# Moving fifteen comparison masks from VectorE to GpSimd in a streamed graph aggregation

## The chip, the cores and the metric

The kernel runs on the eight cores of one Trainium2 chip. Each core does the same program on its own 512 rows of the result and no core waits for another. The time is the device time in microseconds (us) of the slowest core; smaller is better. In the profile PE is TensorE's matmuls, PEld its weight loads, DVE is VectorE, ACT is ScalarE, POOL is GpSimd and SP is SyncE; a q behind a name is that engine's sequencer.

## The reference, cut to what matters

```python
def gnn(cur, inc0):                       # cur 4096 x 256, inc0 4096 x 4096, fp32
    head = (inc0 > 0).astype(inc0.dtype)  # the mask
    head = head / maximum(sqrt(sum(head * head, axis=-1, keepdims=True)), 1e-12)
    inc = inc0 + head
    return (inc @ cur) / sum(inc, axis=-1, keepdims=True)

x = x + gnn(layernorm(x), adj)
x = x + ffn(layernorm(x))   # eight experts of 256 x 256, gates by softmax, threshold and weights
```

## The kernel before

A core owns four groups of 128 rows. Its columns of `adj` come transposed, so that a block of 128 rows of `x` is contracted at a time; there are 32 blocks. The products keep fp32 accuracy with two rounded parts: ScalarE copies a tile into `adj_hi` (rounded), VectorE subtracts to get `adj_lo`; the same for the normalised `x` (`xn_hi`, `xn_lo`). For groups 0 to 2 a third factor, `mask` (1.0 where `adj` > 0), is multiplied too: five matmuls for each block and group. The last group, `JOINED`, has its mask folded into `adj` and needs three.

The work comes in 19 steps. Steps 0 to 10 are the streamed chunks: each brings blocks of `x` and, for groups 0 and 1 together, of `adj`: two blocks (512 columns of `adj`) in steps 0 to 5, four blocks (1024 columns) in steps 6 to 10. Steps 11 to 14 are group 2 and steps 15 to 18 group 3, eight blocks (1024 columns) each; their `x` is there already. TensorE goes through the steps in order, and before step s it waits for `adj_lo_ready`, `mask_ready` (up to step 14) and, in the chunks, `xn_lo_ready`.

The normalisation of a chunk k of `x` goes round three engines. VectorE takes its statistics (`statistics_x`, L636); GpSimd makes the reciprocal deviation with two tiny instructions, a multiply-add (L426) and a power (L428); ScalarE scales the blocks in place (`scale_x`, L492) and copies them to `xn_hi` (L494); VectorE subtracts (`low_x`, L640). The order on each engine is written out by hand in ticks. VectorE's tick k was: mask of chunk k (L647), `low(k)` (`adj_lo`, L654), statistics of chunk k + 2, `low_x(k)`. ScalarE's was: scale and round chunk k, then `high(k + 1)` (`adj_hi`, L483). Steps 11 to 14 have their masks at ticks -1, -1, 5 and 5 of the same list.

SP issues all loads in order. The ring of `x` holds 16 blocks, so from chunk 7 on a load of `x` waits for an earlier `low_x` (L369), and the `adj` load behind it in the queue waits with it. The ring of `adj_in` holds 24 units of 256 columns; from step 9 on a load waits for an earlier `adj_lo` and an earlier mask (L362, L363). The rings of `adj_hi`, `adj_lo` and `mask` hold 12 units and are freed by `step_done`.

After the chunks GpSimd fills `rows` (L440, L443), then makes inverse norms (L448, L451) and the deviations of the second normalisation (L457, L460).

Of the kernel before, what the change touches and what calls it, by code (L numbers as in the profile page):

```python
# [11 lines left out]
ALU = mybir.AluOpType  # L12
# [24 lines left out]
RING = 12  # L37
# [14 lines left out]
X_CHUNKS = len(STEPS)  # L52
# [16 lines left out]
def steps_to_free(s, units):  # L69

    return min(n for n in range(s + 1) if FIRST_UNIT[n] >= FIRST_UNIT[s + 1] - units)
# [8 lines left out]
JOINED_STEP = X_CHUNKS + (JOINED - SHARED) * J // LATE_BLOCKS  # L80
# [42 lines left out]
def build_program():  # L123
    nc = bass.Bass("TRN2", target_bir_lowering=False)
# [11 lines left out]
    with ExitStack() as ctx:  # L136
# [13 lines left out]
        mask = sb("mask", [P, RING * UNIT], F32R)  # L150
# [72 lines left out]
        adj_landed = [sem(f"adj_landed{s}") for s in range(len(STEPS))]  # L223
# [19 lines left out]
        mask_ready = sem("mask_ready")  # L243
        adj_lo_ready = sem("adj_lo_ready")
        step_done = sem("step_done")
# [51 lines left out]
        def dev_steps(k):  # L297
            return DEV_STEPS * k

        def arrived(s):  # L300
            return adj_in[:, place(s, ADJ_RING)]

        def in_ring(t, s):
            return t[:, place(s, RING)]
# [31 lines left out]
        def groups_of(b):  # L336
            return slice(BATCHES[b][0], BATCHES[b][-1] + 1)
# [68 lines left out]
        @block.gpsimd  # L406
        def _(pool):
            nc.gpsimd.memset(minus_half[:, :], -0.5).then_inc(const_step, 1)
            nc.gpsimd.memset(ones[:, :], 1.0).then_inc(const_step, 1)
            nc.gpsimd.memset(ones_16[:, :], 1.0).then_inc(const_step, 1)  # L410
            nc.gpsimd.memset(sign_bias[:, :], -2.0 ** -120).then_inc(const_step, 1)
            nc.gpsimd.memset(ident[:, :], 0.0).then_inc(const_step, 1)
            pool.wait_ge(const_step, CONSTS - 1)
            nc.gpsimd.affine_select(out=ident[:, :], in_=ident[:, :], compare_op=ALU.not_equal, fill=1.0,
                                    base=0, pattern=[[-1, P]], channel_multiplier=1).then_inc(const_step, 1)
            nc.gpsimd.memset(gate_raw[:, :, :], 0.0).then_inc(gate_zeroed, 1)
            nc.gpsimd.memset(xn_hi[:, :, D:DX].bitcast(F32), 1.0).then_inc(ones_ready, 1)
            nc.gpsimd.memset(b_in[:, :], 0.0).then_inc(b_zeroed, 1)


            for t in range(FIRST_TICK, 0):
                k = t - FIRST_TICK
                b = blocks_of(k)
                done = dev_steps(k)
                pool.wait_ge(stats0_done, row_pairs_of(k).stop)
                nc.gpsimd.tensor_scalar(rstd0[:, b], stats0[:, b, 2], 1 / D, LN_EPS, ALU.mult, ALU.add).then_inc(dev0_step, 1)  # L426
                pool.wait_ge(dev0_step, done + 1)
                nc.gpsimd.tensor_tensor(rstd0[:, b], rstd0[:, b], minus_half[:, b], ALU.pow).then_inc(dev0_step, 1)  # L428
                if t == B_LOW_AT:

                    part = b_parts[B_LOW:B_ROWS, :]
                    pool.wait_ge(b_hi_ready, 1)

                    pool.wait_ge(dev0_step, dev_steps(k + 1))
                    nc.gpsimd.tensor_tensor(part, b_in[B_LOW:B_ROWS, :], part.bitcast(F32), ALU.subtract
                                            ).then_inc(b_parts_ready, 1)

                    pool.wait_ge(b_parts_ready, 1)

            nc.gpsimd.memset(rows[:, :, :], 0.0).then_inc(b_rows_step, 1)  # L440
            for i, row in enumerate((0, B_LOW)):
                pool.wait_ge(b_rows_step, i + 1)
                nc.gpsimd.affine_select(out=rows[:, :, :], in_=rows[:, :, :], compare_op=ALU.not_equal, fill=1.0, base=-row,  # L443
                                        pattern=[[-1, PAIRS], [0, P]], channel_multiplier=1).then_inc(b_rows_step, 1)

            def inverse_norms(groups, bounded):

                nc.gpsimd.tensor_scalar(count_least[:, groups], count[:, groups], NORM_EPS ** 2, None, ALU.max  # L448
                                        ).then_inc(count_bounded, 1)
                pool.wait_ge(count_bounded, bounded)  # L450
                return nc.gpsimd.tensor_tensor(inv_norm[:, groups], count_least[:, groups],  # L451
                                               minus_half[:, 0:groups.stop - groups.start], ALU.pow)

            def inverse_deviations(b):
                groups = groups_of(b)
                pool.wait_ge(var_ready, groups.stop)
                nc.gpsimd.tensor_scalar(rstd[:, groups], mean_var[:, groups, 1], LN_EPS, None, ALU.add  # L457
                                        ).then_inc(eps_added, 1)
                pool.wait_ge(eps_added, b + 1)
                nc.gpsimd.tensor_tensor(rstd[:, groups], rstd[:, groups], minus_half[:, groups], ALU.pow  # L460
                                        ).then_inc(rstd_ready, 1)

            pool.wait_ge(count_ready, groups_of(0).stop)
            inverse_norms(groups_of(0), 1).then_inc(inverse_ready, 1)
            inverse_deviations(0)
            pool.wait_ge(count_joined_ready, 1)
            inverse_norms(slice(JOINED, G), 2).then_inc(inverse_joined_ready, 1)
            pool.wait_ge(count_ready, groups_of(1).stop)
            inverse_norms(groups_of(1), 3).then_inc(inverse_ready, 1)
            inverse_deviations(1)  # L470
            inverse_deviations(2)
# [159 lines left out]
        def _(dve):  # L631
# [6 lines left out]
            def low_x(k):  # L638
                dve.wait_ge(xn_hi_ready, k + 1)
                nc.vector.tensor_tensor(x_rows(xn_lo, k), x_chunk(k), x_rows(xn_hi, k).bitcast(F32), ALU.subtract  # L640
                                        ).then_inc(xn_lo_ready, 1)

            def masks(s):
                dve.wait_ge(adj_landed[s], 16)
                if steps_to_free(s, RING):
                    dve.wait_ge(step_done, steps_to_free(s, RING))
                nc.vector.tensor_scalar(in_ring(mask, s), arrived(s), 0.0, None, ALU.is_gt).then_inc(mask_ready, 1)  # L647

            def low(s):

# [212 lines left out]
            for t in range(FIRST_TICK, TICKS):  # L863
                if t < 0:
                    k = t - FIRST_TICK
                    masks(k)
                    low(k)
                    if k == 0:
                        statistics_x(1)
                        low_x(0)  # L870
                    if k + 2 < X_CHUNKS:
                        statistics_x(k + 2)
                    if k > 0:
                        low_x(k)
                if t == GATE_SPLIT_AT:
                    gate_low()
                for b in range(len(BATCHES)):
                    if 0 <= t - DRAIN_AT[b] < len(drain_stages):
                        drain_stages[t - DRAIN_AT[b]](b)
                    if t == NORMAL_AT[b]:  # L880
                        normalise(b)
                        shifts(b)
                    if t == TURN_AT[b]:
                        turn_low(b)
                    if t == GATE_AT[b]:
                        top(b)
                    if 0 <= t - WEIGH_AT[b] < len(weigh_stages):
                        weigh_stages[t - WEIGH_AT[b]](b)
                if t == INVERSE_AT:
                    inverse_joined()  # L890
                if t in JOIN_AT:
                    first = JOINED_STEP + 2 * JOIN_AT.index(t)
                    join((first, first + 1))
                for i, at in enumerate(LOW_AT):
                    if t == at:
                        if X_CHUNKS + i < JOINED_STEP:
                            masks(X_CHUNKS + i)
                        low(X_CHUNKS + i)
                for k, at in enumerate(SPLIT_AT):
                    if t == at:  # L900
                        w_low(k)
                for i, at in enumerate(COMBINE_AT):
                    if t == at:
                        if i < PAIRS:
                            combine_both(SHARED * i)
                        elif i < len(COMBINE_AT) - 1:
                            combine(i - PAIRS + MANY)
                        else:
                            combine_last(len(EXPERTS) - 1)
                if t == FINISH_AT:  # L910
                    finish(MANY + PAIRS - 1)
# [171 lines left out]
```

## Time and profile before

| what | value |
|---|---|
| runs | 116.65, 116.71 and 117.49 us, median 116.71 us |
| profiled execution | 117.61 us; span of its slowest core (core 0) 116.1 us; 1.5 us lie around the span |
| spans of the eight cores | 114.3 to 116.1 us |
| busy in the span of core 0 | PE 107.6, PEld 97.7, DVE 88.8, ACT 59.5, POOL 31.2 us |
| chain that ended last | PE 67%, DMA 12%, DVE 6%, issue 5%, ACT 5% |

A span runs from the first to the last instruction of a core. The chain is followed back from the last instruction to what released each piece of work.

### The profile page before, as it was taken

How to read it: one execution, taken by the hardware profiler on the slowest of the kernel's cores; microseconds unless marked ns; L12 is line 12 of the kernel's file. 1: busy time of each engine (PE TensorE's matmuls, PEld its weight loads, DVE VectorE, ACT ScalarE, POOL GpSimd, SP SyncE). 2: the span in 40 equal slices, each digit the busy share in tenths (PEclk: the TensorE clock that was granted, in tenths of full speed). 3: DMA queues.
4: the chain of work that ended last, by engine and by line, in shares of the span. 5: the costliest groups of instructions: out<-in, count | busy, mean ns of one | idle time of the engine just before them, and what ended most of it. 6: DMA issues, size and time to landing. Idle time of an engine off the chain costs nothing.

```text
span 116.1 us, 2405 instructions; the slowest of 8 cores (114.3 to 116.1 us)
## 1 busy us (share of the span) xinstructions
PE 107.6 (93%) x771; PEld 97.7 (84%) x771; DVE 88.8 (76%) x163; ACT 59.5 (51%) x115; POOL 31.2 (27%) x51
## 2 busy tenths in 40 slices
PE   3979899939999999999999999999999999999980
PEld 1328999929999999999999998888898899787870
DVE  1469999989994788593897998599985570757882
ACT  4259996899949995738997306500430011111100
POOL 5245555643733283003065000008100200200000
PEclk9999999996799999999999999999999999999999
DMA  1999999676999999997000000000000002000101
GB/s 36 265 261 277 329 340 349 199 246 200 224 339 299 311 325 305 335 353 264 23 0 6 0 0 3 0 6 0 3 0 0 0 0 96 0 0 3 45 0 45
DMA packets 6061, 15.92 MB, mean 137 GB/s; under 512 B 1048, under 2 KB 1560, under 8 KB 6048
## 3 DMA queue, kind: packets, MB, share of 16 engines
q1 hardware_dynamic: 6048, 15.76, 43.8%
q8 instruction: 6, 0.10, 0.4%
q14 instruction: 7, 0.06, 0.2%
HBM read 15.23 MB, written 0.52 MB: 136 GB/s over the span
## 4 chain that ended last, share of the span: by engine, by line
PE 67%; DMA 12%; DVE 6%; issue 5%; ACT 5%; SPq 2%; DVEq 0%; ACTq 0%
PE bank L983 13%; DMA adj_in<-adj_shared 12%; PE bank L921 11%; PE bank L923 11%; PE bank L922 11%; PE bank L925 8%; PE bank L926 8%; ACT x_in L492 2%; PE bank L980 2%; DVE xn_lo L640 2%; ACT xn_hi L494 2%; SPq L370 1%; DVE odd_sums L837 1%; DVE x L856 1%; PE bank L954 1%
## 5 line engine op out<-in xcount | busy, mean ns | idle before, releaser
L921 PE MATMUL bank<-xn_hi,adj_hi 128*128 128x258 f32 x128 | 37.4, 292 | 3.2 <-DVE xn_lo L640 3.2
L923 PE MATMUL bank<-xn_hi,adj_lo 128*128 128x258 f32 x128 | 36.5, 285 | 0.0
L922 PE MATMUL bank<-xn_lo,adj_hi 128*128 128x256 f32 x128 | 36.4, 284 | 0.0
L921 PEld LDWEIGHTS bank<-xn_hi,adj_hi 128*128 128x128 f32 x128 | 24.6, 193 | 4.6 <-issue 4.1
L925 PE MATMUL bank<-xn_hi,mask 128*128 128x258 f32 x96 | 27.6, 287 | 0.0
L926 PE MATMUL bank<-xn_lo,mask 128*128 128x256 f32 x96 | 27.5, 286 | 0.0
L922 PEld LDWEIGHTS bank<-xn_lo,adj_hi 128*128 128x128 f32 x128 | 24.6, 192 | 0.3
L923 PEld LDWEIGHTS bank<-xn_hi,adj_lo 128*128 128x128 f32 x128 | 24.6, 192 | 0.0
L483 ACT ACTIVATE adj_hi<-adj_in 128x1024 fp32r<-128x1024 f32 (+1 forms) x19 | 17.4, 918 | 12.8 <-DMA adj_in<-adj_shared 5.5
L654 DVE TENSOR_TENSOR adj_lo<-adj_in,adj_hi 128x1024 fp32r<-128x1024 f32 (+1 forms) x19 | 21.1, 1110 | 2.2 <-ACT adj_hi L483 1.7
L926 PEld LDWEIGHTS bank<-xn_lo,mask 128*128 128x128 f32 x96 | 18.6, 194 | 0.0
L925 PEld LDWEIGHTS bank<-xn_hi,mask 128*128 128x128 f32 x96 | 18.5, 193 | 0.0
L492 ACT ACTIVATE x_in<-x_in,rstd 128x256 f32<-128x256 f32 x32 | 14.6, 521 | 0.8 <-POOL rstd L428 0.8
L983 PE MATMUL bank<-w_lo,x_hi 128*128 128x512 f32 (+1 forms) x34 | 13.0, 383 | 0.0
L983 PE MATMUL bank<-w_hi,x_lo 128*128 128x512 f32 (+1 forms) x34 | 13.0, 382 | 0.0
L983 PE MATMUL bank<-w_hi,x_hi 128*128 128x512 f32 (+1 forms) x34 | 12.9, 381 | 0.0
L640 DVE TENSOR_TENSOR xn_lo<-x_in,xn_hi 128x512 fp32r<-128x512 f32 (+1 forms) x11 | 10.2, 923 | 3.6 <-ACT xn_hi L494 3.6
L636 DVE BATCH_NORM_STATS2 stats<-x_in 128x6 f32<-128x512 f32 x16 | 10.5, 681 | 2.4 <-DMA x_in<-x_all 2.3
L428 POOL TENSOR_TENSOR rstd<-rstd,minus_half 128x2 f32<-128x2 f32 (+1 forms) x11 | 11.6, 1058 | 1.6
L494 ACT ACTIVATE xn_hi<-x_in 128x512 fp32r<-128x512 f32 (+1 forms) x11 | 9.8, 890 | 1.0
L647 DVE TENSOR_SCALAR mask<-adj_in 128x1024 fp32r<-128x1024 f32 (+1 forms) x15 | 9.1, 609 | 0.8 <-PE bank L926 0.7
L448 POOL TENSOR_SCALAR count_least<-count 128x1 f32<-128x1 f32 (+1 forms) x3 | 2.6, 878 | 24.9 <-ACT count L538 22.9
(87 smaller groups left out, 133.1 us busy)
## 6 DMA issues: line engine op xcount, KB each, us to landing
adj_in<-adj_late SPq DMA_DIRECT2D x8, 512.0 KB, 11.2
x_in<-x_all SPq DMA_DIRECT2D x5, 512.0 KB, 6.4
adj_in<-adj_shared SPq DMA_DIRECT2D x5, 512.0 KB, 7.4
x_in<-w_exp SPq DMA_DIRECT2D x4, 512.0 KB, 12.1
x_in<-x_all SPq DMA_DIRECT2D x6, 256.0 KB, 5.7
adj_in<-adj_shared SPq DMA_DIRECT2D x6, 256.0 KB, 7.0
x<-x_own SPq DMA_DIRECT2D x1, 512.0 KB, 9.5
out<-x SPq DMA_DIRECT2D x4, 128.0 KB, 2.0
```

Source lines behind the costliest of these rows:

```text
L428: nc.gpsimd.tensor_tensor(rstd0[:, b], rstd0[:, b], minus_half[:, b], ALU.pow).then_inc(dev0_step, 1)
L483: nc.scalar.activation(in_ring(adj_hi, s), arrived(s), ACT.Copy).then_inc(adj_hi_ready, 1)
L492: nc.scalar.activation(part, part, ACT.Copy, scale=rstd0[:, j:j + 1]).then_inc(x_scaled, 1)
L494: nc.scalar.activation(x_rows(xn_hi, k), x_chunk(k), ACT.Copy).then_inc(xn_hi_ready, 1)
L640: nc.vector.tensor_tensor(x_rows(xn_lo, k), x_chunk(k), x_rows(xn_hi, k).bitcast(F32), ALU.subtract).then_inc(xn_lo_ready, 1)
L654: nc.vector.tensor_tensor(in_ring(adj_lo, s), arrived(s), in_ring(adj_hi, s).bitcast(F32), ALU.subtract).then_inc(adj_lo_ready, 1)
L921: nc.tensor.matmul(agg[g][:, 0:DX], a_hi, x_hi, start=start, stop=False)
L922: nc.tensor.matmul(agg[g][:, 0:D], a_hi, x_lo, start=False, stop=False)
L923: mm = nc.tensor.matmul(agg[g][:, 0:DX], a_lo, x_hi, start=False, stop=stop)
L925: nc.tensor.matmul(agg_m[g][:, 0:DX], m, x_hi, start=start, stop=False)
L926: mm = nc.tensor.matmul(agg_m[g][:, 0:D], m, x_lo, start=False, stop=stop)
L983: mm = nc.tensor.matmul(o, a[:, g % SHARED, h * P:(h + 1) * P], w[:, h, at], start=False, stop=(i == len(parts) - 1))
```

## The change

The function `masks(s)` moves from VectorE's program to GpSimd's, with its two waits (the landing of the `adj` tile and the freeing of the ring). It is the same instruction, a `tensor_scalar` with `is_gt` of an fp32 tile into an fp32r tile. GpSimd makes the mask of chunk k - 1 right after the power of chunk k; those of steps 10, 11 and 12 after the loop; that of step 13 between the first inverse norms and the second normalisation's deviations, and that of step 14 behind these. One wait on its own earlier mask is added before the subtraction of `b_parts`.

```diff
+            def masks(s):
+                pool.wait_ge(adj_landed[s], 16)
+                if steps_to_free(s, RING):
+                    pool.wait_ge(step_done, steps_to_free(s, RING))
+                nc.gpsimd.tensor_scalar(in_ring(mask, s), arrived(s), 0.0, None, ALU.is_gt).then_inc(mask_ready, 1)
+
             for t in range(FIRST_TICK, 0):
...
                 nc.gpsimd.tensor_tensor(rstd0[:, b], rstd0[:, b], minus_half[:, b], ALU.pow).then_inc(dev0_step, 1)
+                if k > 0:
+                    masks(k - 1)
                 if t == B_LOW_AT:
...
                     pool.wait_ge(dev0_step, dev_steps(k + 1))
+                    pool.wait_ge(mask_ready, k)
...
+            for s in range(X_CHUNKS - 1, X_CHUNKS + 2):
+                masks(s)
             nc.gpsimd.memset(rows[:, :, :], 0.0).then_inc(b_rows_step, 1)
...
             inverse_norms(groups_of(0), 1).then_inc(inverse_ready, 1)
+            masks(X_CHUNKS + 2)
             inverse_deviations(0)
+            masks(X_CHUNKS + 3)
...
-            def masks(s):
-                dve.wait_ge(adj_landed[s], 16)
-                if steps_to_free(s, RING):
-                    dve.wait_ge(step_done, steps_to_free(s, RING))
-                nc.vector.tensor_scalar(in_ring(mask, s), arrived(s), 0.0, None, ALU.is_gt).then_inc(mask_ready, 1)
...
                     k = t - FIRST_TICK
-                    masks(k)
                     low(k)
...
                     if t == at:
-                        if X_CHUNKS + i < JOINED_STEP:
-                            masks(X_CHUNKS + i)
                         low(X_CHUNKS + i)
```

## Rows read from the trace of the kernel before

**Rows 1.** Spans and mean granted TensorE clock, two cores of eight.

```profile
core 0: 116.1 us, clock 0.983
core 2: 114.9 us, clock 1.000
```

**Rows 2.** Timeline of PE, core 0: start, duration, what, [idle before <- releaser].

```profile
8.88 0.36 PE L921 MATMUL bank<-xn_hi,adj_hi 128*128 128x258 f32 x1 [0.77 <-DVE xn_lo L640]
...
11.93 0.36 PE L921 MATMUL bank<-xn_hi,adj_hi 128*128 128x258 f32 x1 [0.42 <-DVE xn_lo L640]
...
26.32 0.36 PE L921 MATMUL bank<-xn_hi,adj_hi 128*128 128x258 f32 x1 [2.05 <-DVE xn_lo L640]
```

**Rows 3.** One stretch, core 0: us, busy PE PEld DVE ACT POOL, PEclk, DMA, GB/s.

```profile
26.50:31.00 4.50, 4.50 (x26) 4.50 (x26) 4.50 (x7) 4.41 (x9) 2.12 (x3) 0.62 0.80 217
```

**Rows 4.** Timeline, core 0: what comes ahead of TensorE's step 6.

```profile
20.88 1.06 ACT L483 ACTIVATE adj_hi<-adj_in 128x1024 fp32r<-128x1024 f32 x1 [1.35 <-DMA adj_in<-adj_shared]
...
23.72 1.13 ACT L494 ACTIVATE xn_hi<-x_in 128x1024 fp32r<-128x1024 f32 x1
...
24.95 1.23 DVE L640 TENSOR_TENSOR xn_lo<-x_in,xn_hi 128x1024 fp32r<-128x1024 f32 x1 [0.42 <-ACT xn_hi L494]
```

**Rows 5.** The same place in the timeline of core 2.

```profile
23.18 1.17 ACT L494 ACTIVATE xn_hi<-x_in 128x1024 fp32r<-128x1024 f32 x1
...
25.30 1.20 DVE L640 TENSOR_TENSOR xn_lo<-x_in,xn_hi 128x1024 fp32r<-128x1024 f32 x1
...
26.65 0.36 PE L921 MATMUL bank<-xn_hi,adj_hi 128*128 128x258 f32 x1 [1.45 <-DVE xn_lo L640]
```

**Rows 6.** Groups by form, DVE, core 0: busy us, mean ns | idle before.

```profile
L647 DVE TENSOR_SCALAR mask<-adj_in 128x1024 fp32r<-128x1024 f32 x9 | 6.6, 737 | 0.7 <-PE bank L926 0.7
...
L647 DVE TENSOR_SCALAR mask<-adj_in 128x512 fp32r<-128x512 f32 x6 | 2.5, 418 | 0.1
```

**Rows 7.** Groups by form, POOL, core 0: the deviations of `x`.

```profile
L428 POOL TENSOR_TENSOR rstd<-rstd,minus_half 128x4 f32<-128x4 f32 x5 | 6.9, 1383 | 0.7
L428 POOL TENSOR_TENSOR rstd<-rstd,minus_half 128x2 f32<-128x2 f32 x6 | 4.7, 786 | 0.9
...
L426 POOL TENSOR_SCALAR rstd<-stats 128x2 f32<-128x2 f32 x6 | 1.9, 320 | 6.8 <-DVE stats L636 6.8
```

**Rows 8.** Timeline, core 0, 39 to 46 us: POOL's wide instructions and DVE beside them.

```profile
39.89 1.42 POOL L435 TENSOR_TENSOR b_parts<-b_in,b_parts 4x512 fp32r<-4x512 f32 x1 [4.03 <-ACT b_parts L514]
...
40.07 2.32 DVE L654 TENSOR_TENSOR adj_lo<-adj_in,adj_hi 128x1024 fp32r<-128x1024 f32 x1
...
42.15 0.74 POOL L443 TENSOR_SCALAR_AFFINE_SELECT rows<-rows 128x512 f32<-128x512 f32 x1 [0.20 <-POOL rows L440]
...
42.73 1.23 DVE L640 TENSOR_TENSOR xn_lo<-x_in,xn_hi 128x1024 fp32r<-128x1024 f32 x1 [0.34 <-ACT xn_hi L494]
...
43.08 1.39 POOL L443 TENSOR_SCALAR_AFFINE_SELECT rows<-rows 128x512 f32<-128x512 f32 x1 [0.19 <-POOL rows L443]
...
43.89 1.12 DVE L647 TENSOR_SCALAR mask<-adj_in 128x1024 fp32r<-128x1024 f32 x1
```

**Rows 9.** Timeline, core 0: POOL's and DVE's work before TensorE's step 0.

```profile
7.47 0.70 POOL L428 TENSOR_TENSOR rstd<-rstd,minus_half 128x2 f32<-128x2 f32 x1
...
8.04 0.69 DVE L640 TENSOR_TENSOR xn_lo<-x_in,xn_hi 128x512 fp32r<-128x512 f32 x1 [1.07 <-ACT xn_hi L494]
```

**Rows 10.** Timeline, core 0: powers of chunks 5 and 7, and the scaling of chunk 5.

```profile
16.24 0.69 POOL L428 TENSOR_TENSOR rstd<-rstd,minus_half 128x2 f32<-128x2 f32 x1
...
17.81 0.94 ACT L492 ACTIVATE x_in<-x_in,rstd 128x256 f32<-128x256 f32 x2
...
21.71 1.27 POOL L428 TENSOR_TENSOR rstd<-rstd,minus_half 128x4 f32<-128x4 f32 x1
```

**Rows 11.** Timeline, core 0, after the chunks: ScalarE's signs of group 3, POOL's second normalisation.

```profile
54.34 4.26 ACT L531 ACTIVATE scratch<-adj_in,sign_bias 128x1024 bf16<-128x1024 f32 x4
...
57.80 0.57 POOL L457 TENSOR_SCALAR rstd<-mean_var 128x2 f32<-128x2 f32 x1 [4.29 <-DVE mean_var L733]
```

## The prediction

> **What bounds the kernel now.** I read four views in this order: the spans of the cores, the waits of TensorE in its timeline, the same place on a second core, and GpSimd's own groups.
>
> Core 0 sets the time with a span of 116.1 us; core 2, with a full clock, takes 114.9 us [rows 1]. TensorE has three waits worth naming on core 0: 0.77 us before step 0 (start 8.88), 0.42 us before step 1 (11.93) and 2.05 us before step 6 (26.32), each ended by `low_x` on VectorE [rows 2]. I found no other wait of that size until the tail. So from 26.32 us on the time is TensorE's own work, and a change in the streamed chunks moves the end only as far as it moves the start of step 6. What lies earlier is paid out of the 2.05 us of idle.
>
> Core 0 has an extra loss there: in the stretch 26.5 to 31.0 the granted clock is 0.62 [rows 3], a mixture of the two levels 2.4 and 1.2 GHz. Those 4.5 us lost 4.5 x 0.38 = 1.7 us of work. The idle ahead was 2.05 us on core 0 and 1.45 us on core 2, whose clock reads 1.000 [rows 1, 2, 5]. Without that loss core 0 would end at 114.4 us, and core 2 with 114.9 us would be the slower.
>
> What holds step 6 differs by core. On core 0 it is a load: ScalarE waits 1.35 us for `adj` of chunk 6, starts at 20.88, ends `xn_hi` at 23.72 + 1.13 = 24.85, and VectorE, which had idled 0.42 us for it, starts `low_x` at 24.95 [rows 4]. On core 2 ScalarE ends `xn_hi` at 23.18 + 1.17 = 24.35, but VectorE starts `low_x` only at 25.30 without idle ahead [rows 5]: there VectorE's queue is late by 0.95 us.
>
> **What goes from VectorE.** Fifteen masks, 6.6 + 2.5 = 9.1 us [rows 6]. That is a tenth of VectorE's busy time, but after step 6 nobody on the path waits for it, so those steps give nothing. Before step 6 VectorE is freed of 6 x 0.42 and, for chunk 6, 0.74 us. On core 0 this is worth nothing, since the load and ScalarE are last. On core 2 it is worth at most 0.95 us, then ScalarE is last.
>
> **What GpSimd gets.** No row shows this instruction on GpSimd. The nearest are the two selects over 128x512, also one input, a comparison and one output. The first took 0.74 us, but the VectorE subtraction beside it ended at 40.07 + 2.32 = 42.39, after which it needed only 0.50; the second took 1.39, and from the end of `low_x` at 43.96 only 0.51 [rows 8]. So 512 columns cost 0.50 to 0.74 by the selects. The far bound is the two-input subtraction into an fp32r tile of 512 columns, 1.42 us [rows 8]. I take 0.62 for 512 columns and, by width, 1.1 to 1.25 for 1024, nearer to the selects, since the mask reads one input; the upper bounds are 1.42 and 2.84.
>
> The Trainium skill ("GPSIMD Engine Reference", section 4.1 Engine selection) speaks against such a move: ordinary elementwise work belongs on VectorE, with GpSimd about twice as slow for two inputs and near the line rate for one. The trace agrees for two inputs: 1.42 us here against 0.69 us of VectorE's subtraction of the same width [rows 8, 9]. If the factor of two held for the mask too, it would take 0.84 and 1.47 us by VectorE's rows [rows 6], and the sum below would still come to nothing.
>
> **Does it fit between the deviations?** GpSimd idled 6.8 us ahead of its six two-block deviations [rows 7], 6.8 / 6 = 1.13 us a round. A mask of 0.62 fits with 0.5 to spare. That spare goes on meetings with VectorE: the second select stood 0.88 us behind a subtraction [rows 8], and in turn the `adj_lo` behind the 1.42 us subtraction of GpSimd took 2.32 us where `low_x` of the same width takes 1.23 [rows 8]. If GpSimd meets half a 0.69 us subtraction a round, 0.62 + 0.35 = 0.97 is still under 1.13. VectorE's subtractions are held back in the same way by up to a mask each, about what its own mask cost it; so I count no time won for it, and a tenth or two lost.
>
> **The first mask** comes late for sure. GpSimd issues it behind the power of chunk 1, which ends at 7.47 + 0.70 = 8.17, while `low_x` of chunk 0 runs from 8.04 to 8.73 [rows 9]. So the mask runs from 8.73 to about 9.35 and step 0 starts at some 9.45 instead of 8.88, 0.6 us later (1.4 with the upper bound). The idle before steps 1 and 6, 2.47 us together [rows 2], covers it; without that cover it would be the cost of the change.
>
> **Late deviations.** Everything GpSimd does is in one queue, so a mask waiting for its tile or for VectorE holds the next multiply-add and power, and ScalarE's scaling waits for these. The power of chunk 5 ended at 16.93 and its scaling began at 17.81: 0.88 us of room [rows 10]. After that ScalarE has the 1.35 us for the load on core 0 [rows 4], on core 2 VectorE's 0.95 [rows 5]. So the deviations may come 2.2 us (core 0) or 1.8 us (core 2) late by chunk 6 before step 6 notices. The mask of step 6 itself follows the power of chunk 7, which ends at 22.98 [rows 10]: it is ready by 24.2, 2.1 us early.
>
> **The rest of the queue.** In the four-block chunks a mask of 1.2 us stands against some 5 us of TensorE a step: twice the 11.93 - 8.88 - 0.42 = 2.6 us of step 0 [rows 2]. SP's loads from step 9 on wait for the mask besides `adj_lo`; the later masks of steps 9 and 10 can hold these by about a microsecond. The loads concerned are those of group 3, whose signs ScalarE took at 54.34 without waiting [rows 11], so I cost them at nothing; without that room the count of signs would hold TensorE by the same microsecond. The masks of steps 10 to 12 delay `rows`, needed long after. That of step 13 fits into 4.29 us of idle before the second deviations [rows 11], that of step 14 comes right behind them, and its step begins several us later. The added wait for its own mask before `b_parts` holds nothing that is due.
>
> **Sum:** +0.6 at step 0, up to 0.5 of late subtractions, all of it ahead of step 6 and inside its idle; step 6 moves by between -0.3 and +0.5 us. Against the profiled execution (span 116.1, time 117.61, 1.5 around it) core 0 stays at 116.1 if its clock falls again and ends near 114.5 if it doesn't; then the others set 114.9, or 116.4 as a time. The median of the runs, 116.71, lies near that second case, and I apply the sum to it: **116.7 us**, likeliest between 116.1 and 117.4.
>
> **Rivals.**
> *The mask is long, and GpSimd paces the chunks.* With 1.3 us a mask, 1.3 + 0.35 - 1.13 = 0.5 us is added in each of six rounds, 3.0 us in all: the power of chunk 7 ends at 26.0 instead of 22.98, the mask of step 6 takes another 2.6, and step 6 begins at 28.6, 2.3 us late; at the upper bound of 1.42 and 2.84, 0.64 a round gives 26.8 + 2.84 = 29.6, 3.3 us. That is 119.0 to 120.0 us, 119.3 in the middle. It decides from where mask and meeting exceed 1.13 a round and the room of 2.1 is used up: a mask of about 1.0 us per 512 columns. For it: the fp32r subtraction. Against it: both selects.
>
> *VectorE's queue was the bound, and is relieved.* On core 2 step 6 can come up to 0.95 us earlier, and core 0 gains 1.7 us if its idle stays short enough for the full clock. For it: the lag of 0.95 [rows 5]. Against it: core 0's load, and the subtractions held back. As the slowest core counts and the load is last on some, I price it at -0.7: 116.0 us.
>
> *The clock.* A later step 0 lengthens the idle behind the warm-up from 0.77 to about 1.4 us, more with a longer mask, and the 2.05 us wait was followed by the lower level. If it now happens in most runs on the slowest core: 116.1 + 1.5 = 117.6 us.
>
> **How the numbers follow.** The forecast gets 0.52, the long mask 0.25, relief 0.13, the clock 0.10. A measurement here can tell about 1% from no change, that is 1.17 us. Faster by more needs more than the relief rival's 0.7, 0.06 in all; slower by more comes from nearly all of the long mask, a third of the clock case and the upper end of the forecast: 0.24 + 0.03 + 0.03 = 0.30; the same is left with 0.64. The range reaches from the relief's middle to the long mask's lower half, 115.9 to 119.2 us, leaving out about 0.08 below and 0.12 above.
>
> **What would show it.** In the trace after: a GpSimd group of fifteen masks with a mean near 0.6 and 1.2 us; step 0 on TensorE at about 9.4 us; step 6 still near 26.3 us on core 0 with an idle ahead of it under 2.05; the power of chunk 5 ending before 17.9; VectorE busy about 80 us. I am wrong if the masks take over 1.0 us for 512 columns, if ScalarE's scaling waits for GpSimd in the chunks, if step 6 waits for a mask, or if TensorE waits again after step 6.

## The result, and the profile after

The change makes the kernel slower: 127.78 us median of six runs (127.15 to 128.62) against 117.13 us of the kernel before beside it, a ratio of 1.092 with a 95% interval of 1.086 to 1.098. The forecast was no change, with a range up to 119.2 us. In some executions of these kernels the cores of one die run at a lower clock and end later; the ratios, and the times given with them below, are those of the other executions. The profiled execution took 128.04 us; its slowest core is now core 2.

Spans and clocks answer to [rows 1]; the second fence is the page's busy time with the instructions of each engine, on core 2.

```profile
core 2: 126.5 us, clock 0.987
...
core 7: 124.0 us, clock 1.000
```

```profile
PE 108.5 (86%) x771; PEld 98.0 (77%) x771; DVE 84.7 (67%) x148; ACT 60.0 (47%) x115; POOL 67.0 (53%) x66
```

VectorE lost fifteen instructions but only 4 us of busy time (on core 2 it was 88.5 us before); GpSimd went from 29.8 us on the same core to 67.0. The groups of GpSimd on core 2 (busy us, mean ns | idle before) answer to [rows 6, 7]:

```profile
L425 POOL TENSOR_SCALAR mask<-adj_in 128x1024 fp32r<-128x1024 f32 x9 | 29.1, 3243 | 0.3 <-POOL b_parts L444 0.3
L425 POOL TENSOR_SCALAR mask<-adj_in 128x512 fp32r<-128x512 f32 x6 | 10.2, 1702 | 0.0
...
L432 POOL TENSOR_SCALAR rstd<-stats 128x2 f32<-128x2 f32 x6 | 1.9, 310 | 5.2 <-DVE stats L649 4.9
```

A mask of 512 columns takes 1.70 us in the mean and one of 1024 takes 3.24, where VectorE took 0.42 and 0.74. The idle ahead of the two-block deviations, 6.8 us before, is 5.2, and its two longest pieces lie ahead of chunks 0 and 1. From there to the last mask of the chunks GpSimd has no idle worth naming.

TensorE's timeline on core 2 shows who waits for that (start, duration, what, [idle before <- releaser]); it answers to [rows 2]:

```profile
11.65 0.36 PE L925 MATMUL bank<-xn_hi,adj_hi 128*128 128x258 f32 x1 [4.12 <-POOL mask L425]
...
21.20 0.36 PE L925 MATMUL bank<-xn_hi,adj_hi 128*128 128x258 f32 x1 [0.61 <-POOL mask L425]
...
27.85 0.35 PE L925 MATMUL bank<-xn_hi,adj_hi 128*128 128x258 f32 x1 [0.93 <-POOL mask L425]
...
32.05 0.36 PE L925 MATMUL bank<-xn_hi,adj_hi 128*128 128x258 f32 x1 [1.59 <-POOL mask L425]
...
37.49 0.36 PE L925 MATMUL bank<-xn_hi,adj_hi 128*128 128x258 f32 x1 [0.44 <-POOL mask L425]
...
43.33 0.36 PE L925 MATMUL bank<-xn_hi,adj_hi 128*128 128x258 f32 x1 [0.84 <-POOL mask L425]
...
49.24 0.36 PE L925 MATMUL bank<-xn_hi,adj_hi 128*128 128x258 f32 x1 [0.91 <-POOL mask L425]
...
69.25 0.94 PE L945 MATMUL bank<-ones,scratch 128*128 128x2 bf16 x32 [0.97 <-ACT scratch L544]
...
75.56 0.46 PE L952 MATMUL bank<-inv_diag,ones 128*128 128x128 f32 x2 [1.48 <-DVE inv_diag L694]
```

Step 0 starts at 11.65 us (8.88 on core 0 before), step 3 at 21.20, step 5 at 27.85, and step 6 at 32.05 instead of 26.65 on the same core [rows 5]. Steps 7 to 9 wait again, where TensorE waited for nothing before. Each start follows the end of a mask on GpSimd by a quarter of a microsecond: the mask of step 6 ends at 29.02 + 2.78 = 31.80, that of step 7 at 33.49 + 3.76 = 37.25.

```profile
9.89 1.51 POOL L425 TENSOR_SCALAR mask<-adj_in 128x512 fp32r<-128x512 f32 x1
...
29.02 2.78 POOL L425 TENSOR_SCALAR mask<-adj_in 128x1024 fp32r<-128x1024 f32 x1
...
33.49 3.76 POOL L425 TENSOR_SCALAR mask<-adj_in 128x1024 fp32r<-128x1024 f32 x1
...
49.14 1.29 POOL L444 TENSOR_TENSOR b_parts<-b_in,b_parts 4x512 fp32r<-4x512 f32 x1
...
50.71 9.88 POOL L425 TENSOR_SCALAR mask<-adj_in 128x1024 fp32r<-128x1024 f32 x3 [0.28 <-POOL b_parts L444]
...
62.80 0.23 POOL L459 TENSOR_SCALAR count_least<-count 128x2 f32<-128x2 f32 x1
...
70.15 3.83 POOL L425 TENSOR_SCALAR mask<-adj_in 128x1024 fp32r<-128x1024 f32 x1
74.07 0.22 POOL L459 TENSOR_SCALAR count_least<-count 128x1 f32<-128x1 f32 x1
```

The last four lines are a second loss, in two places. The masks of steps 10 to 12 keep GpSimd until 60.6 us, then `rows` is filled, and only at 62.80 does it come to the inverse norms of the first groups. ScalarE had their counts at 59.48 and waited 3.30 us for the answer, as its timeline says:

```profile
59.48 0.23 ACT L551 ACTIVATE count<-bank 128x1 f32<-128x1 f32 x2 [2.15 <-PE bank L930]
...
64.01 0.84 ACT L560 ACTIVATE agg_sum<-bank,inv_norm 128x256 f32<-128x256 f32 x2 [3.30 <-POOL inv_norm L462]
```

So the signs come late to TensorE (0.97 us). The spread of the last group's inverse norms comes late by another mask: that of step 14 holds GpSimd from 70.15 to 73.98, and only behind it do these norms begin, at 74.07; TensorE waits 1.48 us.

On core 2 the span grew by 11.6 us, from 114.9 [rows 1] to 126.5. Step 6 starts 5.4 us later than before; the count of signs 9.8 us later, at 69.25 instead of

```profile
59.48 0.95 PE L941 MATMUL bank<-ones,scratch 128*128 128x2 bf16 x32
```

in the kernel before. Half of the loss thus lies before step 6, over 4 us between step 6 and the count of signs, and nearly 2 us behind it. The view of the waits sums up the chunks on core 2 (total us, times, longest): deviations behind masks held ScalarE too.

```profile
PE bank L925 <- POOL mask L425: 9.9, 8, 4.1
...
ACT x_in L505 <- POOL rstd L434: 7.6, 8, 2.0
```

### The profile page after: what moved, and what is told of

The parts are those of the page before. It is cut to its first block, busy times and chain, and to the rows that moved or that the text cites. A ratio compares the mean times of both kernels' runs of the same rounds, so it can differ in the third digit from the quotient of the medians.

```text
span 126.5 us, 2406 instructions; the slowest of 8 cores (121.8 to 126.5 us)
## 1 busy us (share of the span) xinstructions
PE 108.5 (86%) x771; PEld 98.0 (77%) x771; DVE 84.7 (67%) x148; ACT 60.0 (47%) x115; POOL 67.0 (53%) x66
## 4 chain that ended last, share of the span: by engine, by line
PE 34%; POOL 26%; issue 20%; DVE 10%; DMA 4%; ACT 1%; SPq 1%; POOLq 0%; DVEq 0%; ACTq 0%
POOL mask L425 18%; PE bank L987 13%; PE bank L925 5%; PE bank L927 5%; PE bank L926 5%; DMA x_in<-x_all 4%; POOL rstd L432 3%; DVE adj_lo L661 2%; PE bank L984 2%; DVE stats L649 2%; PE bank L929 2%; PE bank L930 2%; POOL inv_norm L462 1%; POOL b_parts L444 1%; POOL rows L454 1%
## 5 line engine op out<-in xcount | busy, mean ns | idle before, releaser
L425 POOL TENSOR_SCALAR mask<-adj_in 128x1024 fp32r<-128x1024 f32 (+1 forms) x15 | 39.3, 2626 | 0.3 <-POOL b_parts L444 0.3
L653 DVE TENSOR_TENSOR xn_lo<-x_in,xn_hi 128x512 fp32r<-128x512 f32 (+1 forms) x11 | 11.9, 1085 | 11.2 <-ACT xn_hi L507 11.1
L434 POOL TENSOR_TENSOR rstd<-rstd,minus_half 128x2 f32<-128x2 f32 (+1 forms) x11 | 12.1, 1101 | 1.6
L468 POOL TENSOR_SCALAR rstd<-mean_var 128x1 f32<-128x1 f32 (+1 forms) x3 | 1.6, 519 | 20.7 <-DVE mean_var L740 20.7
```

Of the source, the lines that this page charges most:

```text
L425: nc.gpsimd.tensor_scalar(in_ring(mask, s), arrived(s), 0.0, None, ALU.is_gt).then_inc(mask_ready, 1)
```

## The experiments

Three theories stood at the start. LENGTH: the mask takes GpSimd about 1.5 and 2.8 us by itself, and its single queue then paces the chunks. LOCK: the mask is short and is stretched by VectorE's subtractions. PLACE: the mask stands too far back in GpSimd's queue, whatever its length. FP32R was a variant of the first: the rounded output is what makes it slow.

**The price by itself (e_bench).** The kernel before, with single instructions added on GpSimd behind VectorE's last one.

```diff
+            pool.wait_ge(combined, PAIR * len(EXPERTS))
...
+            alone = [
...
+                lambda: nc.gpsimd.tensor_scalar(mask[:, 0:512], half, 0.0, None, ALU.is_gt),
+                lambda: nc.gpsimd.tensor_scalar(mask[:, 0:STEP], source, 0.0, None, ALU.is_gt),
...
+                lambda: nc.gpsimd.tensor_tensor(plain, source, source, ALU.subtract),
...
+            ]
```

> The kernel before, its fifteen masks on VectorE, with a row of single instructions put on GpSimd after VectorE's last work: the mask over 256, 512 and 1024 columns, the same comparison and a multiplication into plain fp32, into bf16, a two-input subtraction, a select, a memset; then three times four masks of 512 columns, beside eight subtractions, eight comparisons and eight statistics of VectorE. The added work lengthens the run, so only the durations of the added rows count. Theory LENGTH (the mask itself takes GpSimd about 1.5 us for 512 columns and 2.8 us for 1024, with VectorE idle): 0.8 to 0.9, 1.45 to 1.55 and 2.7 to 2.85 us alone. Theory LOCK (the mask is short, and was stretched by VectorE's subtractions): 0.5 to 0.75 us for 512 and 1.0 to 1.4 us for 1024 alone, and 1.4 us or more only beside the subtractions. Theory FP32R (the rounded output makes it slow): the comparison into plain fp32 is well under the 1024-column mask, 1.5 us or less; by LENGTH they are equal.

Groups of GpSimd, core 2 (busy us, mean ns):

```profile
L484 POOL TENSOR_SCALAR x_in<-adj_in 128x1024 f32<-128x1024 f32 x1 | 2.8, 2777 | 0.2 <-POOL x_in L483 0.2
L485 POOL TENSOR_SCALAR scratch<-adj_in 128x1024 bf16<-128x1024 f32 x1 | 2.8, 2772 | 0.2 <-POOL x_in L484 0.2
L483 POOL TENSOR_SCALAR x_in<-adj_in 128x1024 f32<-128x1024 f32 x1 | 2.8, 2768 | 0.2 <-POOL mask L482 0.2
L482 POOL TENSOR_SCALAR mask<-adj_in 128x1024 fp32r<-128x1024 f32 x1 | 2.8, 2767 | 0.2 <-POOL mask L481 0.2
...
L486 POOL TENSOR_TENSOR x_in<-adj_in 128x1024 f32<-128x1024 f32 x1 | 1.9, 1893 | 0.1
...
L481 POOL TENSOR_SCALAR mask<-adj_in 128x512 fp32r<-128x512 f32 x1 | 1.5, 1501 | 0.2 <-POOL mask L480 0.2
...
L489 POOL MEMSET x_in<- 128x1024 f32 x1 | 1.0, 952 | 0.1
...
L480 POOL TENSOR_SCALAR mask<-adj_in 128x256 fp32r<-128x256 f32 x1 | 0.9, 879 | 12.4 <-DVE x L887 12.4
...
L487 POOL TENSOR_SCALAR_AFFINE_SELECT x_in<-adj_in 128x512 f32<-128x512 f32 x1 | 0.6, 614 | 0.2 <-POOL x_in L486 0.2
```

With VectorE idle the mask takes 0.88, 1.50 and 2.77 us for 256, 512 and 1024 columns: LENGTH's numbers. FP32R falls: the same comparison into plain fp32 (L483) takes 2.77, into bf16 2.77 as well, and a multiplication (L484) 2.78. So it is the instruction with one tensor and a constant that is dear, not the comparison and not the output. The select, from which the prediction took its price, needs 0.61 for 512 columns, and a two-input subtraction of 1024 columns, here of a tile from itself, 1.89, less than the one-input mask.

The same run set four masks of 512 columns beside VectorE's subtractions, then beside its comparisons, then beside its statistics (timeline of GpSimd, core 0):

```profile
131.11 6.33 POOL L501 TENSOR_SCALAR mask<-adj_in 128x512 fp32r<-128x512 f32 x4
...
137.90 6.77 POOL L501 TENSOR_SCALAR mask<-adj_in 128x512 fp32r<-128x512 f32 x4
...
144.92 5.85 POOL L501 TENSOR_SCALAR mask<-adj_in 128x512 fp32r<-128x512 f32 x4
```

Beside the statistics four masks take 5.85 us, 1.46 each; beside the subtractions 0.12 us a mask more, beside the comparisons 0.23. The subtractions lasted 6.47 us, as long as the masks, but the eight comparisons only 4.65, so some of those four masks ran alone and 0.23 is too low for a full meeting. LOCK exists, but comes second to the length. In the changed kernel the masks of core 2 are 0.20 (512 columns) and 0.48 us (1024) longer in the mean than alone, 6 x 0.20 + 9 x 0.48 = 5.5 us of GpSimd's 39.3 us of masks; meetings with VectorE are the likely reason, but no run took them away.

**One part alone (e_early, e_mid, e_late).** Masks of steps 0 to 5, 6 to 10, or 11 to 14 on GpSimd at the places of the change, all others at their old places on VectorE, with a semaphore for each engine's masks. The edit of e_early, against the changed kernel:

```diff
+ON_POOL = (0, 1, 2, 3, 4, 5)
...
             def masks(s):
+                if s not in ON_POOL:
+                    return
                 pool.wait_ge(adj_landed[s], 16)
```

> Only the masks of steps 0 to 5 (512 columns) on GpSimd, those of steps 6 to 14 on VectorE as before. LENGTH: a round of GpSimd in the two-block chunks is about 0.3 + 0.85 + 1.5 and some tenths of handing over, 3.1 us, against the 2.1 to 2.4 us at which ScalarE and TensorE go; the mask of step 5 ends near 27.5 us and step 6 starts near 30.3 instead of 26.3: 120 to 121.5 us. LOCK: the six short masks meet few subtractions each; less than 2 us is lost, 117 to 119. PLACE (the loss is that a mask of a chunk stands one deviation too far back in GpSimd's queue, whatever its length): a sixth to a half of the whole, 118.5 to 122, with step 0 alone losing 2.8 us.

> Only the masks of steps 6 to 10 (1024 columns) on GpSimd, the others on VectorE. LENGTH: a round is 0.5 + 1.4 + 2.8 to 3.2 and some tenths, 5.3 us, against 4.8 us of TensorE a step; the mask of step 6 is ready at 26 us, about when it is needed, and about half a microsecond is lost a step: 118 to 119.5 us, with TensorE waiting for masks at steps 7 to 10. LOCK: long masks meet more subtractions than short ones, so these cost at least as much as those of the early steps. PLACE: the masks of the wide steps had over 2 us of room in the kernel before, so nothing is lost: 116.5 to 117.3.

> Only the masks of steps 11 to 14 on GpSimd, the others on VectorE. LENGTH: GpSimd is idle around them; the mask of step 14 ends near 63 us and puts off the inverse norms of the last group by about 1 us, and the spread of these on TensorE by some tenths up to 1 us: 116.7 to 118 us. LOCK and PLACE: no loss, 116.3 to 117.

Measured against the kernel before: e_early 1.029 (1.020 to 1.037), 121.2 us; e_mid 1.012 (1.009 to 1.016), 118.9 us; e_late 1.004 (1.000 to 1.008), 118.0 us. TensorE's last wait for a mask in e_early (core 1),

```profile
28.08 0.36 PE L947 MATMUL bank<-xn_hi,adj_hi 128*128 128x258 f32 x1 [1.10 <-POOL mask L436]
```

its waits in e_mid (core 2)

```profile
27.54 0.36 PE L947 MATMUL bank<-xn_hi,adj_hi 128*128 128x258 f32 x1 [2.35 <-POOL mask L436]
...
33.00 0.36 PE L947 MATMUL bank<-xn_hi,adj_hi 128*128 128x258 f32 x1 [0.46 <-POOL mask L436]
...
38.58 0.36 PE L947 MATMUL bank<-xn_hi,adj_hi 128*128 128x258 f32 x1 [0.60 <-POOL mask L436]
```

and in e_late (core 0), followed by GpSimd's lines ahead of that wait:

```profile
59.51 0.95 PE L966 MATMUL bank<-ones,scratch 128*128 128x2 bf16 x32
...
65.48 0.46 PE L973 MATMUL bank<-inv_diag,ones 128*128 128x128 f32 x2 [1.48 <-DVE inv_diag L712]
```

```profile
60.08 3.83 POOL L436 TENSOR_SCALAR mask<-adj_in 128x1024 fp32r<-128x1024 f32 x1
64.00 0.22 POOL L469 TENSOR_SCALAR count_least<-count 128x1 f32<-128x1 f32 x1
```

The early six masks pace steps 0 to 5 and then stop: step 5 starts at 28.08, about where the full change has it (27.85), and nothing waits for a mask afterwards. In e_mid step 6 starts at 27.54, 0.9 us later than on the same core before [rows 5], and half a microsecond is lost at step 7 and again at step 8, as LENGTH's rounds of 5.3 us against 4.8 said; PLACE had expected no loss. LOCK had expected the wide masks to cost at least as much as the early ones; they cost less than half. In e_late the interval of the slowest core's time reaches no change, but the mean span of all eight cores is clear: 115.9 us against 115.0. So LENGTH's small loss is there, where LOCK and PLACE expected none, and its place is the spread, held by the mask of step 14 as in the full change. The three losses add to 4.5%, half of the 9.2% of the change.

**All masks of the chunks (e_chunks).** The same with steps 0 to 10 on GpSimd, to find the other half.

```diff
+ON_POOL = (0, 1, 2, 3, 4, 5, 6, 7, 8, 9, 10)
```

> The masks of steps 0 to 10 in full on GpSimd at the places of the changed kernel, those of steps 11 to 14 on VectorE. The early ones alone cost 2.9%, the wide ones of the chunks alone 1.2%, the last four alone 0.4%, together 4.5% where all fifteen cost 9.2%. If GpSimd's queue carries its lateness on (an early mask's delay finds no recovery in the wide chunks, since their rounds are full too), these eleven cost much more than 2.9 + 1.2 = 4.1%: 6 to 8%, 125 to 127 us, with waits of TensorE for masks at steps 6 to 10. If the losses simply add and the rest is an interplay with the last four masks, 4 to 4.5%: 122 to 122.8 us.

Measured 1.052 (1.046 to 1.058), 124.6 us: between the two expectations. The early and wide masks together cost 1.1 points more than apart, a difference that the three intervals only just allow; that the lateness of the first is not recovered when the wide rounds are full too would explain it, but is not shown by itself. The larger rest is with the last four masks: 4.0 points on top of the chunks', against 0.4 alone. The timelines of GpSimd and TensorE (core 1) show most of it:

```profile
59.46 0.23 POOL L470 TENSOR_SCALAR count_least<-count 128x2 f32<-128x2 f32 x1 [2.56 <-ACT count L562]
```

```profile
67.71 0.95 PE L967 MATMUL bank<-ones,scratch 128*128 128x2 bf16 x32
...
72.04 0.38 PE L974 MATMUL bank<-inv_diag,ones 128*128 128x128 f32 x2
```

Here GpSimd has been waiting 2.56 us when the counts come at 59.46. In the full change, whose counts come at the same time (59.48), it is behind by the masks of steps 11 and 12 and answers at 62.80, and the count of signs starts 1.5 us later than here. In e_late these masks do no harm there: its count of signs starts at 59.51, no later than on core 2 of the kernel before. Then the mask of step 14 adds its part: from the count of signs to the spread TensorE takes 4.3 us here, but 6.3 us in the full change and 6.0 in e_late. So by the spread the full change is 3.5 us behind this run, 0.4 of it from the chunks; how much of the rest of the 4.0 points is interplay is not shown.

**A shorter mask at the same place (e_half, e_quarter).** GpSimd makes the first half (a quarter) of each mask's columns where the change has the mask, VectorE the rest at its old place.

```diff
-                nc.gpsimd.tensor_scalar(in_ring(mask, s), arrived(s), 0.0, None, ALU.is_gt).then_inc(mask_ready, 1)
+                nc.gpsimd.tensor_scalar(split(s)[0][1], split(s)[0][0], 0.0, None, ALU.is_gt).then_inc(mask_ready, 1)
...
+                nc.vector.tensor_scalar(split(s)[1][1], split(s)[1][0], 0.0, None, ALU.is_gt).then_inc(mask_ready_v, 1)
```

> Each mask is cut in two: GpSimd makes the first half of its columns at the places of the changed kernel, VectorE the second half at its old places; TensorE and SP wait for both. LENGTH: by the rows measured alone GpSimd takes 0.88 us instead of 1.50 and 1.50 instead of 2.77; its round in the two-block chunks falls from 3.1 to about 2.5 us, a little over ScalarE's 2.1, and in the four-block chunks from 5.3 to about 4 us, under TensorE's 4.8: step 6 starts 0.5 to 1.5 us late, 117.5 to 119.5 us. PLACE (what counts is where the masks stand in GpSimd's queue, not how long they are): most of the 10 us stays, over 122. LOCK: as many meetings as before, each of a shorter instruction: about half of the loss stays, 121 to 123.

> The same with a quarter of the columns on GpSimd. LENGTH: about 0.55 us and 0.88 us a mask, the lengths for which the prediction found room; the round of the two-block chunks is about 2.1 us: no loss, 116.5 to 118, with step 0 some 1 us late and nothing of it left at step 6. PLACE: still over 120. LOCK: 118 to 120.

Measured 1.000 (0.995 to 1.004) and 1.001 (0.995 to 1.006). The whole loss is gone with half the columns: PLACE and LOCK, which expected over 120 us for the half, fall as the main cause. LENGTH was even a little pessimistic. GpSimd's masks of the two-block chunks in e_half, core 4:

```profile
L433 POOL TENSOR_SCALAR mask<-adj_in 128x256 fp32r<-128x256 f32 x6 | 5.8, 966 | 0.0
```

A mask of 0.97 us in the two-block rounds costs nothing that can be told, masks of 1.70 us there cost 3% by themselves: the point from which the length decides lies between.

**The place (e_first).** The change in full, but in the chunks each mask right behind the power of its own chunk, a round earlier.

```diff
-                if k > 0:
-                    masks(k - 1)
+                masks(k)
```

> All fifteen masks in full on GpSimd as in the changed kernel, but in the chunks the mask of chunk k stands right behind the power of chunk k, one round earlier than in the changed kernel. LENGTH with the queue: GpSimd begins its masks about 1.5 to 3 us earlier, in the idle ahead of chunk 1, and no step waits a whole round for its mask any more, but its round of 3.1 and 5.3 us is the same: step 6 near 29 us, 120.5 to 124 us, still well above the kernel before. PLACE: all of the loss is in the place, and the time comes back to within 1% of the kernel before, 116.5 to 118.5.

Measured 1.069 (1.058 to 1.079), 125.7 us: above LENGTH's 124 too. The place is worth about 2 points of the 9.2, so PLACE has a share in the loss. TensorE no longer waits for masks in the chunks but for `low_x`: each deviation now has one more mask in front of it, and ScalarE still waits for the deviations (view of the waits, core 4):

```profile
ACT x_in L504 <- POOL rstd L434: 7.4, 9, 1.5
...
PE bank L924 <- DVE xn_lo L652: 6.1, 6, 2.1
```

Most of what the mask gains in the order, the deviation loses; GpSimd's full queue stays.

**Can a share help? (e_two, e_half_first, e_two_again.)** The masks of steps 4 and 5 alone on GpSimd, or the halves, each behind the power of its own chunk. The first line of the cut is that of e_two and e_two_again.

```diff
+ON_POOL = (4, 5)
...
-                if k > 0:
-                    masks(k - 1)
+                masks(k)
```

> Only the masks of steps 4 and 5 on GpSimd, each right behind the power of its own chunk; all others on VectorE as before. LENGTH: 1.5 us fits once or twice between deviations, since ScalarE waits 0.9 us later for these, and VectorE is freed of 0.66 us ahead of step 6, where it was late on some cores: between no change and 0.5 us faster, 116.5 to 117.8. LOCK: the freed time is lost again in held subtractions: no change to 0.5 us slower.

> The masks of steps 4 and 5 on GpSimd behind the power of their own chunk, once more with more rounds: the first look gave 0.9962 with an interval of 0.991 to 1.0013. If VectorE's relief of 0.66 us ahead of step 6 reaches the slowest core, 0.994 to 0.998; if the loads on other cores are last there, 0.998 to 1.001.

> Half of each mask's columns on GpSimd, half on VectorE, and in the chunks GpSimd's half stands right behind the power of its own chunk. The half cut alone gave no change (0.9997), with one wait of 0.87 us for a mask at step 1 that this place removes. By LENGTH the round of 0.3 + 0.8 + 0.9 us and handing over is about ScalarE's 2.1 us, so no step waits for a mask; VectorE is freed of a part of its masks ahead of step 6: no change to 0.5% faster, 116.8 to 117.7 beside 117.7. If the deviations come later by the mask in front of them, 0.2 to 1% slower.

Two masks: 0.996 (0.991 to 1.001), then 0.999 (0.995 to 1.002): no gain that can be told from none. The mean span of all cores did fall, from 114.9 to 114.4 us and from 115.6 to 115.3, but the time is that of the slowest core. The halves behind their own power: 1.005 (1.002 to 1.008), slightly slower, where no change or a gain was expected; by the pattern of e_first later deviations are a candidate, but no run shows it. No version beat the kernel before.

## Why the prediction was wrong

**What bounds the kernel** was read rightly for the kernel before: the end follows step 6 as long as TensorE waits for nothing after it. The change made it wait after it.

**What GpSimd gets** is the step that failed. I took 0.62 us for 512 columns and 1.1 to 1.25 for 1024, from the select, "since the mask reads one input". Measured alone it is 1.50 and 2.77, 2.4 times as much. The select was the wrong relative, and the number of inputs was the wrong reason: alone, the two-input subtraction of 1024 columns took 1.89 us. The far bound, 1.42 for 512 from the `b_parts` subtraction [rows 8], came near the truth. Hardly any of it was a wait, as the same subtraction takes 1.29 us in the changed kernel; but it is another instruction, on four partitions, and that it came near is luck. The 512-column mask lies above even this bound, and the forecast was built on the low end. By the Trainium skill ("GPSIMD Engine Reference", section 4.1 Engine selection) one-input work runs near the line rate; this trace differs, 2.77 us for 1024 columns against 0.95 for a memset and 0.74 for VectorE's mask, and the measurement decides.

**Does it fit between the deviations?** The test was the right one, but it was fed the wrong length. With 0.97 us (e_half) nothing was lost, with 1.70 us GpSimd paced the chunks. Its room was read too large as well: of the 6.8 us of idle [rows 7], 2.28 us lie ahead of chunk 0, where no mask stands,

```profile
4.92 0.35 POOL L426 TENSOR_SCALAR rstd<-stats 128x2 f32<-128x2 f32 x1 [2.28 <-DVE stats L636]
```

which leaves 4.5 / 5 = 0.9 us a round instead of 1.13.

**The first mask** was forecast 0.6 us late, 1.4 at the upper bound. On core 2 step 0 came 2.7 us late: the power of chunk 1 ran from 9.22 to 9.92 instead of 7.47 to 8.17 on core 0 before [rows 9], and then the mask took 1.51. The row was of a favourable core: on six of the eight cores the kernel before began this power only at 8.23 to 8.95 us too, as here on core 1, but its step 0 did not wait for it.

```profile
8.79 0.94 POOL L428 TENSOR_TENSOR rstd<-rstd,minus_half 128x2 f32<-128x2 f32 x1
```

Yet the late start is not what costs most. On core 4 of the changed kernel step 0 starts at 9.85, and step 6 at 31.91 all the same, held by GpSimd's rounds:

```profile
9.85 0.36 PE L925 MATMUL bank<-xn_hi,adj_hi 128*128 128x258 f32 x1 [1.06 <-POOL mask L425]
...
31.91 0.55 PE L925 MATMUL bank<-xn_hi,adj_hi 128*128 128x258 f32 x1 [2.42 <-POOL mask L425]
```

**Late deviations** were allowed 2.2 and 1.8 us by chunk 6, and the mask of step 6 was to be ready by 24.2. It was ready at 31.80, and ScalarE waited 7.6 us for deviations in the chunks, one of the signs that the prediction had named for being wrong.

**The rest of the queue** failed too. I set a mask of 1.2 us against 5 us a step; with 2.8 to 3.8 us, multiply-add and power, a wide round on GpSimd is 37.32 - 31.88 = 5.4 us and more, and steps 7 to 9 wait. I let the masks of steps 10 to 12 delay only `rows`, "needed long after", and overlooked that the inverse norms stand behind `rows` in the same queue. For the mask of step 14 I asked only when its own step begins, not what stands behind it: the inverse norms of the last group. What came after the start of step 6 is 6.2 of the 11.6 us on core 2.

**VectorE's 9.1 us** brought nothing to the path that can be told, as forecast. The meetings were there too, on core 2: `low_x` took 2.03 us at 29.11 beside the mask of step 6, where the same instruction took 1.20 before [rows 5].

```profile
29.11 2.03 DVE L653 TENSOR_TENSOR xn_lo<-x_in,xn_hi 128x1024 fp32r<-128x1024 f32 x1 [1.68 <-ACT xn_hi L507]
```

**The rivals.** "The mask is long, and GpSimd paces the chunks" named the mechanism and had a quarter of the chance, but its price, 119.0 to 120.0 us, ended at step 6: it counted no loss in the wide chunks and none behind them. Relief played no part that can be told. The clock rival's fall came: behind the 4.12 us of idle before step 0 the granted clock on core 2 was 0.57 up to 14.00 us (the column PEclk, as in [rows 3]), between the two levels of 2.4 and 1.2 GHz.

```profile
11.65:14.00 2.35, 2.35 (x12) 2.35 (x13) 1.68 (x3) 1.41 (x4) 2.20 (x3) 0.57 0.76 268
```

But TensorE then waits for a mask at 21.20 again, so the work lost to the clock lies ahead of a wait that GpSimd's queue sets, and core 7, whose clock reads 1.000, took 124.0 us, where the cores of the kernel before took 114.3 to 116.1. The clock does not explain the loss.

## What to carry to other kernels

Price an instruction on another engine by the same instruction on that engine, and measure it if no row has it; a cousin with the same shape can be off by more than two. When work moves into an in-order queue, add up the whole round of that queue and compare it with the round of the engine it feeds, in each stage; then look at what stands behind the moved work when the queue is already late. Pieces that cost little one at a time (2.9, 1.2 and 0.4%) cost 9.2% together; at the count of signs one can see it, where the last masks do no harm alone and hold TensorE once the queue is late.

## What the runs showed of the hardware

GpSimd's `tensor_scalar` cost 0.88, 1.50 and 2.77 us for 256, 512 and 1024 fp32 columns, about 2.5 ns a column and 0.25 us besides, at 1024 columns the same for comparison and multiplication and for fp32r, fp32 and bf16 output (e_bench). A `tensor_tensor` subtraction of 1024 columns of a tile from itself took 1.89 us, a memset of 1024 columns 0.95, a select of 512 columns 0.61. Beside VectorE's comparisons, which covered part of the time, a 512-column mask took 0.23 us longer in the mean than beside its statistics, beside its two-input subtractions 0.12.
